# Another order for prologue, routing and last pair of a gated cross-attention and mixture-of-experts kernel

**Trace summary.** The page is one execution under the profiler, slowest core; times in us unless marked ns, Lnnn a source line. Parts: engine busy times, 40 slices in busy tenths (PEclk is TensorE's granted clock), DMA queues, the critical chain, the costliest instruction groups (busy, mean ns, idle before and its releaser), DMA issues.

```text
span 533.4 us, 11641 instructions
## 1 busy us (share of the span) xinstructions
PE 484.3 (91%) x3602; PEld 320.6 (60%) x3603; DVE 325.8 (61%) x761; ACT 184.1 (35%) x370; POOL 244.8 (46%) x304
## 2 busy tenths in 40 slices
PE   3979989999998998978779999999999999999980
PEld 1436757676767675756356666666666666666640
DVE  2468799898988898884734444444444444444440
ACT  2593747465655665632511111111111111111110
POOL 1040317171717171651425566556665665556651
PEclk9988989999998999999889999999999999999995
DMA  7991346767787767688533555544445444444442
GB/s 251 417 404 72 122 141 184 159 186 164 183 162 204 157 169 163 166 128 122 182 86 63 82 89 84 94 79 79 79 79 84 87 84 84 92 79 79 79 81 37
DMA packets 39995, 71.19 MB, mean 133 GB/s; under 512 B 11104, under 2 KB 11360, under 8 KB 39456
## 3 DMA queue, kind: packets, MB, share of 16 engines
q1 hardware_dynamic: 30048, 49.82, 35.4%
q0 software_dynamic: 9920, 21.01, 21.9%
HBM read 47.31 MB, written 23.50 MB: 133 GB/s over the span
## 4 chain that ended last, share of the span: by engine, by line
DMA 37%; DVE 29%; issue 11%; PE 7%; SPq 6%; ACT 5%; POOL 3%; POOLq 1%; DVEq 0%; ACTq 0%
DMA out<-rows,add_rows 26%; DVE wr L819 6%; DMA meta<-meta_d 6%; DVE rows L1150 4%; DMA wr<-xT 3%; SPq L355 3%; PE u_ps L1250 2%; PE xt_ps L1250 2%; DMA stage<-wsrc 2%; SPq L356 2%; DVE wr L928 2%; DVE stats_x L935 2%; DVE wr L914 2%; DVE mask L963 2%; PE g_ps L1250 1%
## 5 line engine op out<-in xcount | busy, mean ns | idle before, releaser
L530 POOL DMA_INDIRECT out<-rows,add_rows x39 | 62.4, 1599 | 67.4 <-DVE rows L1150 59.3
L1389 PE MATMUL d_ps<-wr,stage 128*128 x351 | 82.1, 379 | 1.0 <-DVE stage L870 1.0
L1372 PE MATMUL u_ps<-wr,slots_t 128*128 x468 | 82.6, 313 | 0.0
L1372 PE MATMUL g_ps<-wr,slots_t 128*128 x468 | 77.8, 317 | 2.2 <-DVE slots_t L1131 1.3
L1150 DVE TENSOR_SCALAR rows<-d_ps,meta,ffn_gate 128x512 f32<-128x512 f32 x39 | 31.6, 810 | 61.8 <-DMA out<-rows,add_rows 56.7
L1250 PE MATMUL u_ps<-ring,ws 128*128 128x256 f16 x480 | 59.3, 281 | 7.9 <-DVE act_h L844 4.2
L1372 PEld LDWEIGHTS g_ps<-wr,slots_t 128*128 128x128 f16 x468 | 46.2, 99 | 32.4 <-issue 4.6
L1250 PEld LDWEIGHTS u_ps<-ring,ws 128*128 128x128 f16 x480 | 47.8, 101 | 18.7 <-DVE act_h L847 4.8
L870 DVE COPY stage<-sim_ps 128x768 f16<-128x768 f16 x39 | 21.8, 558 | 60.4 <-PE sim_ps L1380 60.4
L495 POOL DMA_INDIRECT ring<-hid_d,gather_rows x41 | 41.5, 1013 | 33.3 <-POOL gather_rows L491 32.1
L1389 PEld LDWEIGHTS d_ps<-wr,stage 128*128 128x128 f16 x351 | 34.3, 98 | 37.2 <-issue 1.3
(11 more groups left out here) (190 smaller groups left out, 714.1 us busy)
## 6 DMA issues: line engine op xcount, KB each, us to landing
stage<-wsrc SPq DMA_DIRECT2D x64, 272.0 KB, 4.5
wr<-ssrc SPq DMA_DIRECT2D x4, 1088.0 KB, 15.7
wr<-xT SPq DMA_DIRECT2D x4, 1024.0 KB, 16.4
wr<-x SPq DMA_DIRECT2D x8, 512.0 KB, 6.9
x_d<-wr SPq DMA_DIRECT2D x16, 256.0 KB, 4.4
rows<-x_d SPq DMA_DIRECT2D x16, 256.0 KB, 4.1
out<-rows SPq DMA_DIRECT2D x16, 256.0 KB, 8.3
hid_d<-wr SPq DMA_DIRECT2D x9, 256.0 KB, 3.5
```

The costliest lines, as they stand in the source:

```text
L530: pool.indirect_dma_start(out=out, out_offset=bass.IndirectOffsetOnAxis(add_rows[:, 1 - r:2 - r], 0), in_=rows[:, 1 - r, :], in_offset=Non ...
L1372: mm = pe.matmul(ps[:, 0:F], xs[:, a, c, :], w[:, b, at + c * F:at + (c + 1) * F], start=(c == 0 and i == 0), stop=(c == HC - 1 and i == 2))
L1389: mm = pe.matmul(d_ps[:, p, :], act_t[:, p, a, c, :], w[:, b, DOWN + c * H:DOWN + (c + 1) * H], start=(c == 0 and i == 0), stop=(c == FC - ...
```

**Starting point.**

- median of three runs: 535.25 us
- profiled execution, own time: 535.34 us
- its span: 533.4 us
- TensorE busy: 484.3 us (91%)
- VectorE busy: 325.8 us (61%)
- GpSimd busy: 244.8 us (46%)
- ScalarE busy: 184.1 us (35%)
- TensorE busy from 0 to 20 and 20 to 40 us: 11.44 and 15.01 us
- TensorE busy from 220 to 240 and 240 to 260 us: 15.65 and 15.77 us
- VectorE busy from 100 to 140 us: 36.79 us
- TensorE busy from 280 to 533 us: 238.28 us

**Reference program.**

```python
kv  = ctx @ W_k.T + b_k
sim = (layernorm(x) @ kv) @ kv.T * scale
sim = (sim - mean(sim)) * rsqrt(var(sim) + EPS) * ln_gamma + ln_beta
x   = x + tanh(g_xattn) * softmax(sim)

h      = layernorm(x)
scores = softmax(h @ gate_weight.T)
w, idx = top_k(scores, 2);  w = w / sum(w)
mlp(h, g, u, d) = (silu(h @ g.T) * (h @ u.T)) @ d.T
x = x + tanh(g_ffn) * (sum_k w_k * mlp(h, expert[idx_k])   # F = 352
                       + mlp(h, shared))                   # 704 wide
```

**Patch.** The split of chunks over the steps becomes (4, 8, 8, 8, 8, 8, 8, 12). The calls of the prologue, of the last pair and two calls inside a step stand in another order. The low halves of the first pair's tokens are made by VectorE in place of GpSimd. SyncE's first four chunk loads stand behind the store of the first `x1`, and the load of the first metadata behind all chunks.

```diff
-STEP_CHUNKS = (4, 7, 7, 7, 8, 8, 8, 15)
+STEP_CHUNKS = (4, 8, 8, 8, 8, 8, 8, 12)
...   SyncE, start
-            for i in range(STAGES):
-                load_eighth(i)
-
-            sp.wait_ge(fill_ready, 1)
-            (three stores that clear meta_d, hid_d and out)
...   SyncE, step: load_x1 of the last pair but one moves into step 6
-                for u in range(c - 3, c):
-                    load_eighth(i + u)
+                load_eighth(i + c - 3)
+                load_eighth(i + c - 2)
+                if m == NPAIR - 2:
+                    load_x1(m, 0)
+                    load_x1(m, 1)
+                load_eighth(i + c - 1)
...
             store_x1(0)
+            for i in range(STAGES):
+                load_eighth(i)
             store_tokens(0)
             load_x(2)
+            sp.wait_ge(fill_ready, 1)
+            (the three stores)
             for m in range(NPAIR - 1):
                 step(m)
             i = STEP_FIRST[NPAIR - 1] + STAGES
-            load_x1(NPAIR - 2, 0)
-            load_x1(NPAIR - 2, 1)
             for u in range(4):
                 load_eighth(i + u)
             store_out(NPAIR - 2, 0)
-            load_eighth(i + 4)
             store_out(NPAIR - 2, 1)
-            load_eighth(i + 5)
+            for u in range(i + 4, EXPERT_CHUNKS):
+                load_eighth(u)
             sp.wait_ge(tables_ready, 1)
             sp.wait_ge(slots_scattered, 64 * NPAIR)
             load_meta(0, 0)
             load_meta(1, 1)
-            for u in range(i + 6, EXPERT_CHUNKS):
-                load_eighth(u)
...   GpSimd
             root_x1(0)
-            tokens_low_half(0)
             root_sims(1)
...   ScalarE, prologue
+            square_sims(0)
             prep_kv(1)
-            square_sims(0)
             prep_xkv(0)
-            shared_high(0)
             prep_keys(1)
             prep_kv(2)
-            shared_high(1)
             exp_sims(0)
+            shared_high(0)
             prep_keys(2)
             prep_xkv(1)
-            for c in range(2, 5):
-                shared_high(c)
-            square_sims(1)
+            shared_high(1)
             norm(0)
+            tokens_out(0, 0)
+            tokens_out(0, 1)
             prep_xkv(2)
             prep_kv(3)
-            tokens_out(0, 0)
-            tokens_out(0, 1)
-            shared_high(5)
+            square_sims(1)
+            for c in range(2, 6):
+                shared_high(c)
             exp_sims(1)
...   ScalarE, last pair
-            split_eighth(i)
+            third_tanh(m, 0)
             exp_router(m)
-            third_tanh(m, 0)
-            for u in range(1, 5):
+            for u in range(3):
                 split_eighth(i + u)
             third_high(m, 0)
-            for u in range(5, 8):
-                split_eighth(i + u)
+            split_eighth(i + 3)
             third_tanh(m, 1)
-            split_eighth(i + 8)
+            split_eighth(i + 4)
             third_high(m, 1)
-            split_eighth(i + 9)
+            split_eighth(i + 5)
             third_tanh(m, 2)
-            split_eighth(i + 10)
-            split_eighth(i + 11)
+            split_eighth(i + 6)
             third_high(m, 2)
...   VectorE
+            def first_tokens_low(t):
+                dve.wait_ge(tokens_high, t + 1)
+                dve.tensor_tensor(halves[t][:, 1, :], x_in[:, 0, t, :], halves[t][:, 0, :], ALU.subtract)\
+                   .then_inc(tokens_low, 1)
...   VectorE, step
                 attention_norm(n)
+                if m:
+                    route_place(m - 1)
...   (the next chunks and attention_x_stats)
                 if m:
-                    route_place(m - 1)
                     shared_out(m - 1, 0)
...   (at the end of the step)
-                weight_low(i + c - 1)
+                if m < NPAIR - 2:
+                    weight_low(i + c - 1)
...   VectorE, prologue
+            attention_scale(0)
             center(1)
-            attention_scale(0)
...
-            shared_low(0)
...
             attention_var(0)
+            attention_norm(0)
+            shared_low(0)
+            first_tokens_low(0)
+            router_weights()
+            first_tokens_low(1)
             shared_low(1)
-            attention_norm(0)
             attention_x_stats(1)
             attention_scale(1)
-            router_weights()
             shared_low(2)
...   VectorE, last pair (the whole sequence after)
             route_choose(m)
+            half_low_half(m - 1)
+            third_gate(m, 0)
+            weight_low(i - 1)
             weight_low(i)
-            route_place(m)
-            third_gate(m, 0)
-            half_low_half(m - 1)
             third_hidden(m, 0)
             weight_low(i + 1)
+            weight_low(i + 2)
+            route_place(m)
             slot_tables()
-            weight_low(i + 2)
             weight_low(i + 3)
             shared_out(m - 1, 0)
+            shared_out(m - 1, 1)
+            third_gate(m, 1)
             weight_low(i + 4)
-            shared_out(m - 1, 1)
+            third_hidden(m, 1)
             weight_low(i + 5)
-            third_gate(m, 1)
+            third_gate(m, 2)
             weight_low(i + 6)
-            third_hidden(m, 1)
+            third_hidden(m, 2)
             weight_low(i + 7)
...   TensorE, prologue
             first_columns()
+            sims(0)
             prep_kv(1)
-            sims(0)
             prep_xkv(0)
+            prep_keys(1)
             prep_kv(2)
-            prep_keys(1)
...
             prep_xkv(2)
-            prep_kv(3)
             turn_tokens(0, 0)
             turn_tokens(0, 1)
+            prep_kv(3)
...   TensorE, last pair
             third_gate(m, 0)
-            router_ranks(m)
             third_up(m, 0)
             pair_down(m - 1, 0)
+            router_ranks(m)
             pair_down(m - 1, 1)
```

More of the change, by code:

```diff
@@ L359, in _ @@
             store_x1(0)
+            for i in range(STAGES):
+                load_eighth(i)
             store_tokens(0)
             load_x(2)
+            sp.wait_ge(fill_ready, 1)
+            sp.dma_start(meta_d.rearrange("(p c) k -> p (c k)", p=P),
+                         fill.rearrange("p c k -> p (c k)")).then_inc(cleared, 16)
+            sp.dma_start(hid_d[T:T + P, :], zero.bitcast(fp16)).then_inc(cleared, 16)
+            sp.dma_start(out[T:T + P, :], zero).then_inc(cleared, 16)
             for m in range(NPAIR - 1):
@@ L732, in _ @@
             m, i = NPAIR - 1, STEP_FIRST[NPAIR - 1]
-            split_eighth(i)
+            third_tanh(m, 0)
             exp_router(m)
-            third_tanh(m, 0)
-            for u in range(1, 5):
+            for u in range(3):
                 split_eighth(i + u)
             third_high(m, 0)
-            for u in range(5, 8):
-                split_eighth(i + u)
+            split_eighth(i + 3)
             third_tanh(m, 1)
-            split_eighth(i + 8)
+            split_eighth(i + 4)
             third_high(m, 1)
-            split_eighth(i + 9)
+            split_eighth(i + 5)
             third_tanh(m, 2)
-            split_eighth(i + 10)
-            split_eighth(i + 11)
+            split_eighth(i + 6)
             third_high(m, 2)
-            for u in range(i + 12, EXPERT_CHUNKS):
+            for u in range(i + 7, EXPERT_CHUNKS):
                 split_eighth(u)
@@ L1098, in _ @@
             route_choose(m)
+            half_low_half(m - 1)
+            third_gate(m, 0)
+            weight_low(i - 1)
             weight_low(i)
-            route_place(m)
-            third_gate(m, 0)
-            half_low_half(m - 1)
             third_hidden(m, 0)
             weight_low(i + 1)
+            weight_low(i + 2)
+            route_place(m)
             slot_tables()
-            weight_low(i + 2)
             weight_low(i + 3)
             shared_out(m - 1, 0)
+            shared_out(m - 1, 1)
+            third_gate(m, 1)
             weight_low(i + 4)
-            shared_out(m - 1, 1)
+            third_hidden(m, 1)
             weight_low(i + 5)
-            third_gate(m, 1)
+            third_gate(m, 2)
             weight_low(i + 6)
-            third_hidden(m, 1)
+            third_hidden(m, 2)
             weight_low(i + 7)
[L1116 to L1119, removed]
             half_low_half(m)
-            for u in range(10, 14):
-                weight_low(i + u)
+            for u in range(i + 8, EXPERT_CHUNKS - 1):
+                weight_low(u)
             shared_out(m, 0)
-            weight_low(i + 14)
+            weight_low(EXPERT_CHUNKS - 1)
             dve.wait_ge(eighth_low, EXPERT_CHUNKS)
```

**Forecast.** The prediction took the end to move with the start of the slot loop, 269.24 us before. Its terms, -2.0 + 2.0 - 1.0 - 6.0 = -7.0 us, gave about 528.3 us, range 523.5 to 533 us.

**Effect.** New time over old: 1.0077, so slower.

The kernel after the change took 540.15 us (median of four runs, 537.18 to 541.64), and the kernel before 535.2 us beside it (four runs): a ratio of 1.0077, 95% interval 1.005 to 1.0103. By these two timings it is slower or the same, and the gain of 7 us that was forecast is in neither.

A forecast was written before the change was run, and what follows sets the result against it.

The forecast's parts named there:

- -2.0 us in the prologue: Prologue: first normalisation goes first and VectorE supplies the first tokens' low halves; 2.0 us estimated to stay gained.
- +2.0 us for three more expert weight chunks in steps 1 to 3: Steps 1 to 3: eight chunks a step, 27.11 us, for seven, 26.43 us; about 3 x 0.68 = 2.0 us lost.
- -1.0 us from routing results placed earlier: Steps 1 to 3: earlier routing results free the PSUM ranks earlier and shorten TensorE's wait; 1.0 us given back.
- -6.0 us in the last pair: Last pair: TensorE's waits of 3.74 and 4.23 us, together 8.0 us, mostly go; 6.0 us taken as gain.
- three chunks fewer also remain to be loaded: Last pair: fewer chunk loads left, named in support of the 6.0 us gain; no size of its own.
- The strongest way to the other side: Late metadata load and scatters delay the first gather by all 8.0 us, chunks cost 2.0, prologue gives nothing: about 537 us.

**Why the prediction was wrong.**

The forecast was 528.3 us, from -2.0 us in the prologue, +2.0 us for three more expert weight chunks in steps 1 to 3, -1.0 us from routing results placed earlier, and -6.0 us in the last pair. The kernel took 540.15 us when first timed and 535.81 us when timed again, beside 535.2 and 535.77 us of the kernel before.

**The main cause: in the last pair the waits were taken from TensorE, but the supply of weight chunks was not made faster.** The forecast saw 3.74 us of wait for the router's ranks and 4.23 us for the hidden values of the second of three parts (thirds) of the shared MLP, and took 6.0 of these 8.0 us as gain. Both waits went (0 and 0.43 us). TensorE then stood 8.89 us (7.38 us in a second trace) for the low half of the last hidden values, which VectorE makes in 0.43 us, behind the low half of a weight chunk that landed 15.12 us after its issue. From the start of step 6 to the second routed slot the changed kernel took 68.90 and 66.99 us in two traces, the kernel before 69.06 us: 0.2 to 2.1 us gained of 6.0. Counted to the third slot, from which on all three traces need the same time, it is 0.5 us lost and 1.6 us gained (75.85 and 73.76 us for 75.37 us). The failed step is the -6.0 us: it took waits of TensorE that vanish as time that the slot loop gains, and it counted "three chunks fewer also remain to be loaded" as a help, as if a chunk load were as long as before. From 228 to 262 us a chunk landed 5.7 us after its issue in the kernel before, and 11.4 and 10.2 us in the two traces of the change (medians). The last chunk load was issued at 262.5 and 260.6 us for 262.2 us before, though three fewer had been left.

**In the changed kernel the metadata scatters slow the loads, and a run shows it.** The scatters of the last two pairs are eight indirect transfers of 128 small entries each. With them left out of the changed kernel, chunk loads landed in 4.0 us in place of 11.4 us and stores of output rows in 2.6 us in place of 14.8 us; the stretch shrank to 60.40 us, and the kernel took 530.04 us (0.9901 of before, interval 0.9872 to 0.9929). That is 5.8 us under the change, about the size of the 6.0 us that was forecast. Whether the kernel before would gain as much without them was not run, so it is not shown that the scatters took just this gain. With the scatters kept and the last loads cut from 272 to 32 KB, these small loads still took 6.3 us, and the kernel 533.06 us. How a scatter slows other transfers stays open. The Trainium skill, page "DMA: Bandwidth & Descriptors", section "Specifications", says that transfers below 512 B are done by read-modify-write and miss the line rate. In the trace the scatter queue moved 308 packets with 0.01 MB in all from 228 to 262 us, so they lie far below that size; that they are done in this way, or slow others by it, no run here shows.

That the scatters fall worse in the changed kernel is read from the traces alone and not shown by a run, as the kernel before has the same eight. Before, the eight were issued from 231.17 to 241.3 us, and loads issued after 254 us landed in 2.8 us. In the changed kernel the ranks came at 237.34 in place of 233.52 us, the scatters were issued from 232.24 to 246.0 us, and the loads were all issued by 262.8 us, most of them while scatters were on their way. Not all of the slow transfers are theirs: a store of output rows issued at 222.00 us, ten us before the first of the eight, landed after 13.18 us, and the chain of waits that ends at TensorE's 8.89 us begins with it. In other orders of the changed kernel, with the same scatters, the median landing was 5.8 to 9.1 us.

**No order tried inside the last pair gained.** With the last pair in its old order on all engines, the kernel took 536.03 us. With only the low half that TensorE waited for moved ahead of the chunk on VectorE, it took 537.03 us: the 8.89 us went, 4.5 us came back at the first gather and 2.6 us at the hidden values of the second third. In each of these orders TensorE waits at another instruction, and the third slot begins at 283.26 and 283.17 us, between the 281.87 and 284.25 us of the change.

**Steps: +1.0 us was forecast, +2.91 and +2.07 us came.** The three additional chunks were priced at 2.0 us and cost 1.3 in the one trace that shows them alone: with eight chunks and the routing results in their old place steps 1 to 5 took 134.51 us, 1.34 us more than before. The -1.0 us for placing the routing results earlier was the miss: the early place brought 0.7 to 1.6 us more, not 1.0 less. TensorE's waits for the ranks in PSUM did vanish (3.5 us before), as the forecast said. The waits of TensorE from 60 to 228 us in the kernel after:

```profile
PE u_ps L1253 <- DVE act_h L841: 8.8, 6, 1.9
PE misc L1242 <- DVE before L970: 5.3, 6, 1.7
PE sim_ps L1207 <- DVE wr L901: 1.1, 1, 1.1
PE u_ps L1253 <- DVE act_h L838: 0.2, 1, 0.2
```

In the kernel before they were:

```profile
PE u_ps L1250 <- DVE act_h L847: 3.7, 4, 1.9
PE misc L1231 <- DVE ranks L975: 3.5, 5, 1.5
PE misc L1239 <- DVE before L970: 1.6, 3, 0.7
PE sim_ps L1204 <- DVE wr L907: 0.5, 1, 0.5
```

So TensorE waited less for the ranks and more for VectorE's hidden values and counts. VectorE, the fuller engine in the steps, had become later: the low halves of the chunks were now made while GpSimd made the low halves of the tokens, and one took 884 ns on average for 746 ns before, three in a row 3.92 us for 1.99 us. The Trainium skill, page "SBUF — State Buffer", section "SBUF: two separate sides", says that a VectorE instruction with two SBUF inputs and a GpSimd instruction that reads SBUF exclude each other from a shared port pair. The trace agrees in kind: GpSimd's two halves took 1.33 and 1.56 us there, for 1.16 us where only the statistics of x lay under one in the kernel before, and the statistics of x, with one input, do not stretch where they lie under the same halves, as in the kernel before (1.28 us for two). With the routing results put back behind the low halves of the chunks, one of these took 751 ns and the kernel 533.45 us (0.9943 of before, 0.9923 to 0.9964, clear of the 0.9981 to 1.0032 of the change).

This second cause has a limit. In the kernel before, with seven chunks in steps 1 to 3, the same early routing stretched the low halves as much (881 ns) and cost nothing: 534.63 us against 535.77 us, steps 1 to 5 at 133.01 for 133.17 us. That the stretch costs time only where added chunks leave VectorE no slack would fit both totals, but it is not shown, and one row speaks against it: steps 4 and 5 have eight chunks in both kernels, and the early routing cost them 0.07 us there (54.13 for 54.06 us). Why it costs in the one kernel and not in the other stays open. Of the 2.4 us that the late place gains on the change, the traces place 0.7 to 1.6 us in the steps; where the rest comes from stays open.

**Prologue: -2.0 us was forecast, -1.38 and -0.83 us came.** The first tokens were turned 3.9 us earlier, but TensorE then waited 2.76 us for the last keys. The direction was right; that 2.0 us would stay was an estimate, and this wait was not in it.

**The strongest way to the other side** was a metadata load behind the last weights and the later scatters, which would hold the first gather. The load came at 263.89 us for 252.27 us, and the first gather followed it at 266.85 us for 263.10 us; the first slot was held by it and by the delayed down products alike. That way was priced at 537 us, between the two measurements, but with all of 8.0 us lost in the last pair and none gained in the prologue, so that the number is near is in part luck.

What stays open too is the difference between 540.15 and 535.81 us for one and the same kernel. Its two traces differ by 2.2 us, 1.9 of them in the last pair (68.90 and 66.99 us), where the chunk loads landed in 11.4 and 10.2 us. The first four runs took 537.18, 539.36, 540.95 and 541.64 us at mean granted clocks of 0.978, 0.977, 0.971 and 0.967, but the kernel before ran in 535 us at 0.970, so the clock alone does not explain it. Only the fastest of the four has a trace.

**What to carry to other kernels.**

Where an engine waits for a result behind a staged load, price the load in that stretch, with the traffic that will run beside it; here a new order of calls alone only moved the wait. Small indirect scatters beside bulk loads that something waits for are worth a run without them, since they can own that stretch. When instructions are moved on VectorE, look which GpSimd instruction will then lie under them, and test whether the stretch costs time: in one kernel it did, in the other it did not.

**What the runs showed of the hardware.**

- With eight scatters of 128 small entries the median landing of 272 KB loads was 11.4 us (10.2 us in a second trace), without them 4.0 us; that of 256 KB stores was 14.8 (12.9) and 2.6 us. From 228 to 262 us the scatter queue itself held 0.6% of the transfer engines' time and the ordinary queue 87.8% for 3.77 MB; without the scatters the ordinary queue held 54.4% for 4.96 MB. The cost shows in the ordinary packets, not in the scatters' own. It depends on what lies beside them: in the kernel before, with the same eight, the loads landed in 5.7 us.
- VectorE instructions of two SBUF inputs and GpSimd's element-wise subtractions stretched each other (three low halves of chunks 1.99 to 3.92 us, a low half of tokens 1.16 to 1.56 us); VectorE's statistics of one input stayed at 1.28 us for two.
- While TensorE stood 8.89 us the granted clock fell from 1.00 to 0.50 (1.2 GHz) and was still 0.50 from 264 to 268 us, after it had started again; a down product there took 5.31 us for 3.40 us.
- One kernel unaltered gave medians of 540.15 and 535.81 us on two occasions, while the kernel before gave 535.2 and 535.77 us beside it. Four runs on one occasion did not settle the time of this kernel.
